# Moving five steps in a hand-written step order: a one-core attention and gated network on Trainium2

**Profiler page.** How to read it: one execution, slowest core, us unless ns; L and a number is a source line. 1 busy time by engine, 2 the same in 40 slices (tenths; PEclk the granted TensorE clock), 3 DMA queues, 4 the chain that set the end, 5 groups by cost and what they waited for, 6 DMA issues and landing times. The chain is left out here.

```text
span 5114.3 us, 184542 instructions
## 1 busy us (share of the span) xinstructions
PE 4966.4 (97%) x76184; PEld 4074.9 (80%) x76184; DVE 3407.3 (67%) x8316; ACT 3108.0 (61%) x8073; POOL 2889.0 (56%) x2509
## 2 busy tenths in 40 slices
PE   7999999999999999999999999999999999999998
PEld 5887888878878878787787877878888888878887
DVE  7667676666766667666676666766667676676765
ACT  4556665566655666556666566665566655666655
POOL 5546565565655656555565555655546555465654
PEclk9999999999999999999999999999999999999999
DMA  2321111121111211112111211211112112121111
GB/s 85 120 73 64 70 55 74 46 74 58 55 74 46 75 58 55 74 56 73 50 58 70 74 55 50 77 52 74 55 62 70 46 74 76 40 70 69 52 62 30
DMA packets 61263, 325.85 MB, mean 64 GB/s; under 512 B 6416, under 2 KB 23824, under 8 KB 43536
## 3 DMA queue, kind: packets, MB, share of 16 engines
q1 hardware_dynamic: 49632, 297.26, 15.4%
q0 software_dynamic: 10800, 16.78, 1.7%
HBM read 288.33 MB, written 34.08 MB: 63 GB/s over the span
## 5 line engine op out<-in xcount | busy, mean ns | idle before, releaser
L1603 POOL TENSOR_TENSOR q_lo<-q_mix,q_hi 128x512 fp32r<-128x512 f32 x512 | 661.0, 1291 | 868.5 <-ACT q_hi L1059 868.4
L1072 ACT ACTIVATE probs<-bank_S,neg_max 128x512 f32<-128x512 f32 x1024 | 699.2, 684 | 738.9 <-DVE neg_max L1333 645.3
L772 PE MATMUL bank_S<-k_hi,q_lo 128*128 128x512 f32 x2048 | 878.4, 429 | 38.9 <-POOL q_lo L1603 25.0
L1333 DVE TENSOR_REDUCE neg_max<-bank_S 128x1 f32<-128x512 f32 x1024 | 696.2, 687 | 301.4 <-PE bank_S L774 296.1
L773 PE MATMUL bank_S<-k_lo,q_hi 128*128 128x512 f32 x2048 | 805.0, 393 | 0.7 <-issue 0.7
L774 PE MATMUL bank_S<-k_hi,q_hi 128*128 128x512 f32 x2048 | 805.3, 393 | 0.0
L1598 POOL TENSOR_TENSOR q_mix<-q_rope,w_pre 128x256 f32<-128x256 f32 x1024 | 634.7, 647 | 43.8 <-POOL q_lo L1603 0.4
L789 PEld LDWEIGHTS bank_M<-mixer_n,probs 64*64 64x64 f32 x32768 | 529.8, 135 | 156.5 <-issue 138.0
L789 PE MATMUL bank_M<-mixer_n,probs 64*64 64x64 f32 x32768 | 597.0, 221 | 8.7 <-DVE o_locT_lo L1442 3.4
L1629 POOL TENSOR_TENSOR l_probs<-l_probs,l_inv 128x1024 f32<-128x1024 f32 (+1 forms) x256 | 430.6, 1690 | 270.5 <-DVE l_inv L1436 269.6
L1614 POOL TENSOR_TENSOR inv_norms<-norms_c,minus_half 128x16 f32<-128x16 f32 x128 | 417.1, 3258 | 259.9 <-DVE norms_c L1370 258.1
(11 more groups left out here) (160 smaller groups left out, 11374.9 us busy)
## 6 DMA issues: line engine op xcount, KB each, us to landing
w_qkv_hi<-split_qkv SPq DMA_DIRECT2D x30, 1536.0 KB, 9.6
w_qkv_lo<-split_qkv SPq DMA_DIRECT2D x30, 1536.0 KB, 6.3
w_hi<-split SPq DMA_DIRECT2D x30, 1408.0 KB, 6.1
w_lo<-split SPq DMA_DIRECT2D x30, 1408.0 KB, 6.0
w_hi<-split SPq DMA_DIRECT2D x30, 768.0 KB, 5.3
w_lo<-split SPq DMA_DIRECT2D x30, 768.0 KB, 7.2
w_o_hi<-split_o SPq DMA_DIRECT2D x30, 512.0 KB, 3.7
w_o_lo<-split_o SPq DMA_DIRECT2D x30, 512.0 KB, 4.6
```

What stands on the lines that cost most here:

```text
L772: mm(bank[k][:], q_lo[q], k_hi[:, s, :], start=(s == 0), stop=False)
L1072: fn(probs[:, n % PB, :], bank[k][:], ACT.Exp, bias=neg_max[:, n % 2:n % 2 + 1], accum_out=row_sum[:, n % 4:n % 4 + 1]).then_inc(emptied[k ...
L1333: v.tensor_reduce(neg_max[:, n % 2:n % 2 + 1], bank[k][:], AX.X, ALU.max, negate=True)\
L1603: g.tensor_tensor(q_lo[:, c % QB], q_mix[:], q_hi[:, c % QB].bitcast(F32), ALU.subtract)\
```

**Starting point.**

- median of three runs: 5117.18 us
- profiled execution: 5116.08 us
- its span: 5114.3 us
- TensorE (PE) busy: 4966.4 us, 97%
- VectorE (DVE) busy: 3407.3 us, 67%
- ScalarE (ACT) busy: 3108.0 us, 61%
- GpSimd (POOL) busy: 2889.0 us, 56%
- mean granted TensorE clock: 0.996

**Task.**

```python
x = L0_attn_x
xn = _layernorm(x, axis=-1)
s = _L0_attn_ref(xn, ...)        # 16 heads of 16, heads mixed before and after the softmax
g = _silu(_L0_ffn_ref(xn, ...))  # two layers
x = x + s * g
```

```python
# in _L0_attn_ref
logits = jnp.einsum('bhid,bhjd->bhij', q, k) * SCALE
logits = jnp.einsum('bhij,gh->bgij', logits, Wpre)
attn = jax.nn.softmax(logits, axis=-1)
attn = jnp.einsum('bhij,gh->bgij', attn, Wpost)
out = jnp.einsum('bhij,bhjd->bhid', attn, v)
# in _L0_ffn_ref, one of two layers
qkv = shift_token(x) @ wqkv
q = l2norm(q) * qs; k = l2norm(k) * ksc
q, k = rotary_xpos(q, k)
x = x + local_attention(q, k, v) @ wo      # 8 heads of 64, windows of 128
h = layernorm(shift_token(x)) @ w1 + b1
x = x + (a * gelu(g)) @ w2 + b2
```

**Change tried.** Five steps of `ORDER` change places. `part.1` stands ahead of `qkv.0.0` and `join.0.0` rather than behind them. `k_turn.0.3` stands behind `mixers.3 scores.8`, and `local_scores.0.0` behind `scores.9`. `scores.34` stands between `q_turn.1.1` and `k_turn.1.1`. No instruction is added, removed or resized, and the strings of the first and the last batch stay.

```diff
 ORDER = """
-expand.0 part.0 expand.1 qkv.0.0 join.0.0 part.1 scores.0 scores.1 qkv.0.1 scores.2 expand.2 bound q_turn.0.0 mixers.0
+expand.0 part.0 expand.1 part.1 qkv.0.0 join.0.0 scores.0 scores.1 qkv.0.1 scores.2 expand.2 bound q_turn.0.0 mixers.0
 join.0.1 part.2 k_turn.0.0 expand.3 qkv.0.2 q_turn.0.1 k_turn.0.1 scores.3 scores.4 part.3 mix.0 join.0.2 mixers.1
...
-sigmoid.0 part.5 expand.6 q_turn.0.3 k_turn.0.3 mixers.3 scores.8 part.6 local_scores.0.0 scores.9 mix.3
+sigmoid.0 part.5 expand.6 q_turn.0.3 mixers.3 scores.8 k_turn.0.3 part.6 scores.9 local_scores.0.0 mix.3
...
-q_turn.1.1 k_turn.1.1 scores.34 join.1.2 scores.35 expand.20 mix.16 part.20 qkv.1.3 k_turn.1.2 q_turn.1.2 mixers.17
+q_turn.1.1 scores.34 k_turn.1.1 join.1.2 scores.35 expand.20 mix.16 part.20 qkv.1.3 k_turn.1.2 q_turn.1.2 mixers.17
```

**Forecast.** TensorE, busy 97% of the span, was taken as the bound, so only its waits could give time. Terms 0.2 + 0.3 + 0.9 = 1.4 us a batch, 19 us in 14 batches, gave 5098 us, range 5082 to 5113.

**Outcome.** The kernel needs nearly the same time, 0.37% less.

With the steps moved the kernel took 5098.22 us (median of six runs, 5090.7 to 5103.31), against 5116.41 us for the kernel before in the same comparison (5109.8 to 5125.04). The ratio is 0.9963, with a 95% interval of 0.9953 to 0.9973: 18 us faster, about 1.3 us in each of the 14 middle batches. Four steps change places, not five: `part.1`, `k_turn.0.3`, `local_scores.0.0` and `scores.34`.

The account below looks back on a forecast made before the run.

Parts of the forecast that it names:

- What bounds the kernel: Whole kernel: TensorE, busy 97% of the span, is the limit, so time comes only from its few waits.
- the terms 0.2, 0.9 and 0.3 us a batch: Predicted gains from the low half's move, tile 34's move, and the move of k_turn.0.3 with the local scores; sum 1.4 us.
- The low half moved ahead of the first qkv: Third score tile's wait for q_lo: of 1.16 us some 0.1 to 0.75 stays, 0.2 us a batch in the sum.
- Its first half: Low half fits GpSimd's idle 2.25 us; ScalarE's first square starts at about 1327.3, norms and power some 0.8 us late.
- VectorE hands the delay on: VectorE, busy without a gap, passes the delay on: scaled k up to 0.8 us later, k_turn.0.1 waits 0.4 to 1.2 us.
- The prediction's own worst case: At k_turn.0.1: a new wait of 1.2 us, said to leave 0.1 us of the 1.16 us gained.
- Tile 34 between the turns: scores.34 fills k_turn.1.1's 1.04 us wait for scaled k: about 1.0 us kept, 0.9 us a batch in the sum.
- k_turn.0.3 behind tile 8, local scores behind tile 9: scores.8 fills k_turn.0.3's 0.4 us wait for its bank: 0.3 us a batch gained, local scores coming later on VectorE.
- later local scores as the way to a slower kernel: With the first square's delay they open new waits, 2.8 us a batch: about 5137 us; slower by over 0.2% had chance 0.09.

**Why the prediction was right in its sum and wrong in its parts.**

**What bounds the kernel: right.** TensorE was taken to be the limit, so that only its waits could give time. Its busy time went from 4966.4 to 4967.6 us and the span from 5114.3 to 5096.0 us.

**The main cause.** The changed order serves the middle batches, 1 to 14 of 0 to 15. The kernel is faster because two waits of TensorE per middle batch are gone: that of the third score tile for its low half of the queries (1.16 us), and that of k_turn.1.1 for the scaled k (1.04 us). One move puts the low half of the queries ahead of the first qkv, the other puts a tile of scores ahead of k_turn.1.1. With those two moves alone, and k_turn.0.3 and the local scores where they were, the kernel took 5084.1 us, 31 us under the 5115.2 us of the kernel before (ratio 0.9941, 0.9929 to 0.9952). The moves of k_turn.0.3 and local_scores.0.0 take part of it back: made alone they gave 5125.1 us, 10 us slower (ratio 1.0024, 1.0014 to 1.0033). The sum came out at 5098.2 us, the predicted 5098, by luck: the terms 0.2, 0.9 and 0.3 us a batch measured about 1.1, 0.9 and -0.7, and the error of one met that of the other.

**The low half moved ahead of the first qkv: mis-sized.** The prediction gave it 0.2 us a batch; with this move alone the kernel was 16 us faster (5099.3 us), 1.1 us a batch. Its first half held: the low half fits into GpSimd's idle 2.25 us, and ScalarE's first square comes late (by 1.23 us, the power by 0.59 us). The step that failed is the one after it, that VectorE hands the delay on and the scaled k of k_turn.0.1 comes up to 0.8 us later. It came 0.5 us earlier, and the turn waited 0.21 us, not 0.4 to 1.2. Of the 0.59 us only 0.19 reached the next block's power. The rest was more than made good because VectorE no longer waited 1.26 us for the late third tile; its sum, a little behind that tile's maximum, started earlier and no longer met GpSimd's two products for the next queries: they took 1.21 us, not 1.87. Also, the removed wait gave more than its 1.16 us: the next turn starts 1.44 us earlier. The bracket counts from the modelled end of the last matmul. In a dense row these matmuls of 512 columns start 0.23 us apart, though each is recorded as 0.39 us long, which hides 0.16 us; and the first one after the wait was followed after 0.34 us instead of 0.23. That makes 1.16 + 0.16 + 0.11 = 1.43 us. (The prediction's own worst case, a new wait of 1.2 us, leaves nothing of 1.16, not 0.1.)

**Tile 34 between the turns: right.** The prediction's sum took 0.9 us a batch, its text about 1.0. With this move alone the kernel was 13 us faster (5102.0 us), 0.9 us a batch; in the one profiled execution the steps behind it start 1.18 us earlier in the batch.

**k_turn.0.3 behind tile 8, local scores behind tile 9: wrong in sign.** A gain of 0.3 us a batch was predicted; it was a loss of about 0.7 us (10 us in 14 batches alone, and 0.9963 against 0.9941 on top of the other two moves, about 11 us). The step that failed is that the move keeps most of the 0.41 us for which k_turn.0.3 waited, with room on VectorE for the later local scores. VectorE follows the same order: it takes the maximum of tile 9 first, and the next local step on TensorE stands only one mix behind the first, so it waits 0.68 us. ScalarE's copy of the mix comes later too, and `values.0` waits for it, 0.2 us in most batches and up to 0.7. By the starts of the steps, these waits take just what the move had saved: when `values.0` starts, the kernel with this move alone is 0.03 us a batch behind the kernel before, and the changed kernel 0.06 us behind the one with only the other two moves. The prediction named later local scores as the way to a slower kernel, but gave them no share of the sum.

So the +0.3 us is gone by then, but the loss of 0.7 us is not yet there. It comes from something the prediction did not have, gaps inside `values.0` that no semaphore ends. In one profiled execution of each, the changed kernel falls 14.8 us behind the one without this move between the start of a batch and `half_turn.0`, summed over the 14 middle batches: 0.95 us before `values.0` starts, 10.1 us inside it, the rest behind it. Four batches (1, 2, 11 and 12) hold 12.1 us of it; in them `values.0` took 3.9 to 5.1 us, and at most 2.13 us without this move. Each of these gaps ends 1.2 to 1.6 us after a 16 KB read of the queue that the profile calls `q8 instruction` has ended. By this timing TensorE waited there for its own instructions: the read began 0.9 to 1.5 us after `values.0` did, and without this move 1.1 to 1.7 us ahead of it.

**What stays open.** Why these reads begin later is not shown. On top of the other two moves, they do so in these four batches only with both halves of the move in place (k_turn.0.3 behind tile 8 and the local scores behind tile 9). With either half alone, `values.0` took at most 2.44 us in the four batches, and the kernel lost 0.5 to 0.7 us a batch before `values.0` by its own wait instead: 0.68 us for the banks of the local scores, or 1.42 us for VectorE's copy of k. No run changed how instructions reach TensorE, and the 3.7 us lost behind `values.0` were not followed up.

**What to carry to other kernels.**

Where all engines walk one order, a step moved to fill a wait of the busiest engine moves on the others too: check, for each other engine, what its part of the moved step now stands in front of, and which bank or buffer that holds back. A move worth one microsecond a batch can be read from the trace before it is made, but not its second-order effects, so several moves made at once should be timed one by one: here one of three cost a third of what the others brought. Where a dense row of short matmuls takes longer than usual and no semaphore ends the gap, look at the instruction queue's reads before the order is blamed. An agreement of the total says nothing of the terms; the offset of each step from the start of its batch, taken from two traces, shows the terms, batch by batch, since a mean hides that four batches carry most of a loss.

**What the runs showed of the hardware.**

The gaps inside values.0 stand at fixed places in the instruction stream, whatever the order around them: 26 and 38 matmuls before the step's end in batches 1 and 2, and 6, 18, 30 and 42 in batches 10 to 13, 12 matmuls earlier with each further batch. Which of them occur, and how long they are, differs from kernel to kernel. First the timeline of the kernel after at values.0 of three batches in a row (xN is the number of matmuls behind the gap):

```profile
3247.11 0.31 PE L808 MATMUL bank_M<-mixed,v_heads 128*32 128x64 f32 x6 [1.49 <-issue]
...
3561.11 0.49 PE L808 MATMUL bank_M<-mixed,v_heads 128*32 128x64 f32 x18 [1.89 <-issue]
...
3876.61 0.65 PE L808 MATMUL bank_M<-mixed,v_heads 128*32 128x64 f32 x30 [1.99 <-issue]
```

The kernel with only the low half of the queries and tile 34 moved has the first of them, and none at x18 and x30:

```profile
3242.52 0.31 PE L808 MATMUL bank_M<-mixed,v_heads 128*32 128x64 f32 x6 [1.03 <-issue]
```

The kernel before has the first two, of 1.31 and 1.47 us. By their timing these gaps are waits for instructions. The page of the profile of every kernel here has this line (packets, MB, share of the DMA engines):

```profile
q8 instruction: 610, 9.99, 0.8%
```

Its packets are reads of 16 KB, a median of 7.1 to 7.3 us apart, and take 0.9 us or more. In the eight traces there are 96 gaps of 0.6 us or more in `values` steps that no semaphore ends. All 96 end 1.21 to 1.55 us after such a read has ended. Where the read begins against the start of values.0 tells the kernels apart (us, one execution of each):

```
batch                                     1      2     11     12
after: read begins                     0.90   1.48   1.05   1.00
       values.0 took                   3.92   5.12   4.15   4.25
low half, tile 34 only: read begins   -1.06  -1.65  -1.07  -1.07
       values.0 took                   1.99   1.99   2.13   1.99
```

The Trainium skill, "Runtime: NRT & Kernel Launch", section "Instruction fetch mechanics", says that each engine's instruction memory is refilled in blocks while the kernel runs, and that crossing a block's end is mostly hidden. The trace agrees on the blocks, and most of the 610 reads leave no gap, but these are not hidden: at values.0 they cost up to 2.3 us.

GpSimd's power of 128x16 elements took 3.81 to 3.92 us in the 47 of 128 cases in which VectorE's sum was running at its start, and 2.9 us in all others, among them 77 in which the sum began while the power ran (kernel before and changed kernel alike). So an overlap at the start of such an instruction cost 0.9 to 1.0 us and a later one nothing, to either of the two.
